# A gated two-layer block on eight cores: one pool of PSUM banks, attention in half-heads, row tiles on two engines, a new order of work

## The chip, the cores and the metric

One Trainium2 chip, all eight cores, each with its own four of 32 batches. No core talks to another. The metric is the device time of the slowest core in microseconds. A core has TensorE (matrix products, results only into the eight PSUM banks of 128 x 2 KB), VectorE and ScalarE (both read PSUM), GpSimd (does not read PSUM here) and SyncE, which here issues the DMAs. The engines run their own instruction streams and meet at semaphores.

## The reference, cut to what matters

```python
x = x + tanh(g_xattn[0]) * L0_xattn(layernorm(x), ctx, Wq, bq, Wk, bk, Wv, bv)
x = x + tanh(g_ffn[0])   * L0_ffn(layernorm(x), w1, b1, w2, b2)
x = x + tanh(g_xattn[1]) * L1_xattn(layernorm(x), ctx, ctx)
x = x + tanh(g_ffn[1])   * L1_ffn(layernorm(x), gate_w, lb_bias, w1, w2, cfc, cproj)
# L0_xattn: rows of the query scaled by ten steps s = 3.9*s*(1-s) of sigmoid(norm), and by a wave;
#   Q, K, V = projections; FFT over the 256 rows; times a filter;
#   out = Re IFFT( hamilton( hamilton(Qf, Kf), Vf ) )        quaternion products over 4 x 64 columns
# L0_ffn: rmsnorm, round(x*127/rowmax) @ ternary(w1) + b1, gelu (erf), the same with w2 and 1024 columns
# L1_xattn: 16 heads of 16, causal softmax(q k^T / 4) v
# L1_ffn: 8 experts, top 2 by gate, sigmoid weights; expert = relu(x w1^T)^2 w2^T; plus a shared one
```

x and ctx are 32 x 256 x 256 in float32.

## The kernel before, in words

Rows lie on partitions, two row tiles of 128 for each batch (`TILES`). Each batch goes through four stages:

- **a**: row statistics, the sigmoid and the ten logistic steps (`logistic`), keys transposed to `k_t` ("keys"), the discrete Fourier transform of the context ("ctx") and of the query ("dft") as products with a 256-column matrix, projections ("proj_kv", "proj_q"), and the Nyquist row of the spectrum, which is handled apart: 12 small transposes, then quaternion products of 64 x 4 numbers on GpSimd (`nyquist_products`).
- **f**: VectorE expands K, V and Q to matrices of sums ("kv_mat", "q_mat"), multiplies Q by K and the result by V (`hamilton(n, piece)`, n = 0 and 1, eight products of 128 x 256 each), forms the spectrum, TensorE transforms back ("inverse", four products with the spectrum and two with the Nyquist row), x1 is the residual sum. Then the feed-forward layer: "centre", GpSimd's chain to the scale K1, "int1" (scale and round on VectorE by adding `MAGIC`, cast to bf16), transposes, "ffn1", "gelu", "amax", GpSimd's chain to K2, "int2", transposes, "ffn2".
- **b**: attention. "qstats", "qpad" (a high and a low half-precision part of each query), transposes to `q_t`, twelve rounds of scores of 512 columns whose row maxima VectorE takes ("max0" to "max5", two rounds each); the maxima go into the padded query, which is transposed again ("shift"); twelve rounds of exponentials ("exp0" to "exp5": TensorE, ScalarE, then GpSimd masks the diagonal), "mix" (times v), "heads", "y", "moe" (transpose), "logits".
- **e**: nine experts (`ROUND`): "up" fills a bank, ScalarE applies relu into `relu_sb` and squares it, "down" fills another, VectorE adds it times the gate to the accumulator `xacc`.

`ORDER` is a list written out by hand, and every engine walks it and issues its own part of each step in that order. An engine never passes a step, so a wait holds all that stands behind it on that engine. Stages of different batches are interleaved by it: a of the next batch beside f, b of one batch beside f of the next, e beside both. Stage "p" prepares constants: the ternary weights of the feed-forward layer are made on the chip (sum of absolute values on VectorE, a product with ones, then three passes of 2048 columns for each weight on VectorE).

PSUM is split in rings: two banks each for a, f and b, and one each for up and down. A fill waits till the fill two before it in its ring is drained (`Ring.wait_free`). The scores of a pair of rounds are issued round by round; heads of one round lie in one half of the array's rows. GpSimd copies v out of the context into `v1_all`, and copies the sum before the experts into `xacc`. SyncE's queue carries all loads in order: x and ctx of batch 0, constants, the ternary weights, batch 1, late constants, batch 2, the expert weights, batch 3, then the stores.

## Time and profile before

| | us |
|---|---|
| median of 3 timed runs (lowest, highest) | 396.58 (395.83, 396.69) |
| profiled execution, slowest core (core 4): span | 402.1 |
| the same, fastest core (core 7): span | 391.9 |
| busy on core 4: TensorE / weight loads | 319.6 / 221.5 |
| VectorE / ScalarE / GpSimd | 242.0 / 160.5 / 127.6 |

The span runs from a core's first to its last instruction; the profile shows nothing else of that execution's time, so the span of its slowest core stands for it. Busy times of an engine are sums over its instructions; TensorE's records overlap, and their ends are modelled, so a busy TensorE is not one at its peak. The granted clock is a share of 2.4 GHz: 0.50 is the level of 1.2 GHz.

### The profile page before, as it was taken

What the parts mean: (1) busy time and instruction counts of PE and PEld (TensorE: products, weight loads), DVE (VectorE), ACT (ScalarE), POOL (GpSimd) and SP (SyncE); (2) the same over time, 40 slices, a digit from 0 to 9 for tenths busy, and PEclk for the clock granted to TensorE, in tenths of its full rate; (3) what the DMA queues carried; (4) which work ended last, traced back from release to release, by engine and by line L of the source; (5) the groups of instructions that cost most, each with busy time, mean ns of one, the idle gap of its engine ahead of it and who ended that gap; (6) DMA issues with size and microseconds to landing.
All of it is one profiled execution on the core that took longest, in us unless ns stands there. A gap on an engine that the chain in (4) does not pass through costs nothing.

```text
span 402.1 us, 5264 instructions; the slowest of 8 cores (391.9 to 402.1 us)
## 1 busy us (share of the span) xinstructions
PE 319.6 (79%) x1805; PEld 221.5 (55%) x1810; DVE 242.0 (60%) x620; ACT 160.5 (40%) x246; POOL 127.6 (32%) x365
## 2 busy tenths in 40 slices
PE   1750387637777899999998989999888898879995
PEld 1440152422334567856575666577667655558884
DVE  1389955569903866888544867994688461153322
ACT  2301015421272583412466545155654524622331
POOL 6005286324073570112471580425241101420000
PEclk9986557865556888887887799999999998998999
DMA  6997000000000000000000000000000000000000
GB/s 178 302 344 257 0 0 27 2 1 1 2 0 2 0 1 2 1 2 0 2 0 2 27 0 2 0 2 1 2 0 28 0 2 0 2 0 29 0 0 26
DMA packets 5963, 12.50 MB, mean 31 GB/s; under 512 B 1265, under 2 KB 4785, under 8 KB 5426
## 3 DMA queue, kind: packets, MB, share of 16 engines
q1 hardware_dynamic: 5938, 12.18, 9.6%
q8 instruction: 14, 0.23, 0.3%
q14 instruction: 11, 0.09, 0.1%
HBM read 11.13 MB, written 1.05 MB: 30 GB/s over the span
## 4 chain that ended last, share of the span: by engine, by line
PE 64%; DVE 19%; ACT 6%; issue 4%; POOL 3%; DMA 1%; SPq 0%; DVEq 0%; ACTq 0%; POOLq 0%
PE up L807 16%; PE down L816 16%; PE b L603 6%; PE a L653 3%; PE b L621 3%; PE f L708 3%; PE a L686 3%; DVE prod_sb L1201 3%; PE b L585 2%; DVE q_pad L1360 2%; PE f L748 2%; PE f L710 2%; PE b L644 2%; ACT probs L832 1%; PE f L732 1%
## 5 line engine op out<-in xcount | busy, mean ns | idle before, releaser
L807 PE MATMUL up<-y_t,moe_sb 128*128 128x256 f32 x288 | 76.3, 412 | 2.0 <-ACT relu_sb L941 1.7
L816 PE MATMUL down<-moe_sb,relu_sb 128*128 128x256 f32 x288 | 74.7, 405 | 1.5 <-DVE xacc L1436 1.5
L807 PEld LDWEIGHTS up<-y_t,moe_sb 128*128 128x128 f32 x288 | 56.9, 204 | 13.4 <-ACT relu_sb L941 2.6
L816 PEld LDWEIGHTS down<-moe_sb,relu_sb 128*128 128x128 f32 x288 | 56.3, 201 | 12.3 <-issue 4.0
L1436 DVE SCALAR_TENSOR_TENSOR xacc<-down,gate,xacc 128x256 f32<-128x256 f32 x64 | 27.9, 477 | 46.7 <-PE down L816 46.5
L941 ACT ACTIVATE relu_sb<-up 128x512 f32<-128x512 f32 x36 | 21.4, 595 | 73.2 <-PE up L807 73.2
L1080 POOL TENSOR_SCALAR_AFFINE_SELECT probs<-probs 128x256 f32<-128x256 f32 (+1 forms) x48 | 23.3, 507 | 63.8 <-ACT probs L832 63.1
L1360 DVE TENSOR_REDUCE q_pad<-b 128x2 f16<-128x512 f32 (+1 forms) x48 | 31.4, 692 | 6.5 <-PE b L603 6.0
L832 ACT ACTIVATE probs<-b 128x512 f32<-128x512 f32 x48 | 26.0, 592 | 9.4 <-PE b L603 9.2
L832 ACT ACTIVATE q_t<-b 128x1024 f16<-128x1024 f16 x16 | 15.5, 1021 | 30.9 <-PE b L644 30.9
L708 PE MATMUL f<-prod_sb,idft_sb 128*128 128x256 f32 x32 | 13.2, 553 | 13.4 <-DVE prod_sb L1222 13.4
L943 ACT ACTIVATE relu_sb<-relu_sb 128x512 f32<-128x512 f32 x36 | 22.7, 630 | 1.1
L1201 DVE TENSOR_TENSOR prod_sb<-mat_q,mat_kv 128x256 f32<-128x256 f32 x64 | 22.5, 416 | 0.1
L603 PE MATMUL b<-k_t,q_t 64*128 64x256 f16 (+1 forms) x128 | 22.0, 281 | 0.0
L603 PE MATMUL b<-q_t,k_t 64*128 64x256 f16 (+1 forms) x128 | 16.3, 277 | 6.3 <-ACT probs L832 4.4
L585 PE MATMUL b<-mask_sb,ident_sb 128*128 128x256 bf16 (+1 forms) x48 | 17.4, 362 | 4.6 <-DVE q_pad L1360 4.0
L1003 POOL TENSOR_TENSOR nyq_prod<-nyq 64x16 f32<-64x16 f32 x8 | 2.9, 360 | 52.3 <-ACT nyq L880 52.0
L832 ACT ACTIVATE k_t<-a 128x1024 f16<-128x1024 f16 x8 | 7.8, 1021 | 28.9 <-PE a L644 28.9
L644 PE MATMUL a<-identh_sb,k_pad 128*128 128x128 f16 x64 | 6.8, 292 | 14.4 <-DVE k_pad L1229 14.4
L644 PE MATMUL b<-identh_sb,q_pad 128*128 128x128 f16 x128 | 10.4, 247 | 9.5 <-DVE q_pad L1351 6.7
L1304 DVE SCALAR_TENSOR_TENSOR hid<-f,st,b_sb 128x512 f32<-128x512 f32 x16 | 11.2, 743 | 10.8 <-PE f L732 10.8
L686 PE MATMUL a<-wkv_sb,dc_t 128*128 128x512 f32 x32 | 16.5, 665 | 0.7 <-issue 0.7
(182 smaller groups left out, 539.9 us busy)
## 6 DMA issues: line engine op xcount, KB each, us to landing
moe_sb<-in_moe_t SPq DMA_DIRECT2D x2, 2304.0 KB, 18.0
probs<-in_w_t SPq DMA_DIRECT2D x2, 1024.0 KB, 10.6
x_all<-in_x SPq DMA_DIRECT2D x4, 256.0 KB, 10.5
ctx_all<-in_ctx_in SPq DMA_DIRECT2D x4, 256.0 KB, 6.3
out_x<-xacc SPq DMA_DIRECT2D x4, 256.0 KB, 2.2
wkv_sb<-in_wkv_t SPq DMA_DIRECT2D x1, 512.0 KB
b_sb<-in_b SPq DMA_DIRECT2D x1, 512.0 KB, 11.1
dft_sb<-in_dft SPq DMA_DIRECT2D x1, 256.0 KB, 5.0
```

What stands on the lines that cost most here:

```text
L585: mm(ps, ident16_sb[:], mask_sb[:].unsqueeze(1).broadcast_to([P, 2 if wide else 4, P]), start=True, stop=False, skip_group_check=True)
L603: last = mm(Bb.bank((kind, n))[:, i * w:(i + 1) * w], left[:, rows], right[:, cols], start=kind == "exp", stop=True, skip_group_check=True)
L644: last = nc.tensor.transpose(tp[:, c, t * 128:(t + 1) * 128], pad[:, at:at + 2, :].rearrange("p h j -> p (h j)"), identh_sb[:])
L686: last = mm(A.bank(key)[:, :], dc_t[:, m, kc * 128:(kc + 1) * 128], wkv_sb[:, m, :], start=m == 0, stop=m == 1)
L708: mm(o, idft_sb[:, part, c * 128:(c + 1) * 128], spec_out[:, part].rearrange("p c n -> p (c n)"), start=part == 0, stop=False)
L807: last = mm(up_ps[:, m * S:(m + 1) * S], moe1_sb[:, c, at + m * 128:at + (m + 1) * 128], y_t[:, c, u % BUFS, :], start=c == 0, stop=c == 1)
L816: last = mm(down_ps[:, t * 256:(t + 1) * 256], relu_sb[:, g % HIDDEN_BUFFERS, m, t * 128:(t + 1) * 128], moe2_sb[:, m, at:at + 256], start ...
L832: nc.scalar.activation(out_ap, in_ap, func, scale=scale).then_inc(ring.s_drained["act"], 1)
L1080: g.affine_select(out=diagonal, in_=diagonal, compare_op=ALU.is_ge, fill=0.0, base=0, pattern=[[0, len(chunks)], [1, 128]], channel_multip ...
L1201: last = v.tensor_tensor(prod[:, kind, k].rearrange("p (i j) n -> p i j n", i=2), left[:, l_part, column].unsqueeze(2).broadcast_to([P, 2, ...
L1360: drained(Bb, v.tensor_reduce(o, Bb.bank(("row_max", n))[:, :].rearrange("p (h k) -> p h k", k=w), AX.X, ALU.max, negate=True))
L1436: last = v.scalar_tensor_tensor(sums, down_ps[:, n * 256:(n + 1) * 256], w, sums, ALU.mult, ALU.add)
```

## The change

- **PSUM**: the eight banks form one pool. `place_fills` goes through the order and gives each fill of every stage the next bank in turn; a fill waits till the fill that last had its bank is drained (`wait_free`).
- **Hamilton products**: (QK)V becomes Q(KV). New stage "k" on VectorE ("kv_mat", "kv_re", "kv_im") makes `key_value`; stage f keeps one product ("ham0" to "ham3").
- **Attention**: `ROUNDS` pairs the twelve rounds so that the first three pairs and the last three hold the lower and the upper eight heads. "shift", "query_T" and "mix" are split in two, one for each eight heads. A pair's score products alternate between its two rounds, and so between the two halves of the array's rows.
- **Row tiles on two engines**: of "centre", "int1" and "int2" VectorE does row tile 0 and ScalarE row tile 1. The rounded values stay float32 with `MAGIC` added, are transposed as float32, and the drain subtracts `MAGIC` and casts; "int2_T" has four fills instead of two. GpSimd's chains to K1 and K2 shrink to three instructions; the rest (`quant_cols`) is on VectorE. For batches 1 to 3 "query" is on ScalarE.
- **Statistics**: batches 1 to 3 have their statistics, sigmoid and logistic steps together as one group; batch 0's logistic steps move from VectorE to GpSimd.
- **Ternary weights**: the sums, the rounding and the last pass go to ScalarE, VectorE keeps one clipping pass for each weight.
- **Copies**: `v1_all` is loaded by DMA in pieces of 16 numbers (`load_values`, eight loads); `xacc` and `xw_all` are gone, the sums stay in `x_all`.
- **Inverse**: the wait for the Nyquist result stands before the product that reads it.
- **Order**: new, with 15 steps "spin": two products of 128 x 512 in bf16 each, into bank 7, that nobody reads.

```diff
+def place_fills():
+    fills, spins_end = [], 0
...
+    bank, before, latest = {}, {}, {}
+    at = 0
+    for n, fill in enumerate(fills):
+        if n < spins_end and at == BANKS - 1:
+            at = 0
+        bank[fill], before[fill], latest[at] = at, latest.get(at), fill
+        at = (at + 1) % BANKS
 def attention_round(n):
-    r, g = n // 4, n % 4
-    return (g, [2 * r, 2 * r + 1], 256) if r < 2 else (g, [0, 1, 2, 3], 128)
+    if n < 8:
+        return [8 * (n // 4) + n % 4, 8 * (n // 4) + 4 + n % 4], 256
+    return [8 * (n // 2 - 4) + n % 2 + 2 * i for i in range(4)], 128
+            if name == "kv_mat":
+                A.wait_drained(eng, it, ("proj_kv", 0))
+                A.wait_drained(eng, it, ("proj_kv", 1))
+                link(quaternion_matrices(eng, mat_kv, raw_kv))
+                return
+            part = 0 if name == "kv_re" else 1
+            products(eng, prod_kv[:, 0], key[:, 0], value[:, part])
+            link(products(eng, prod_kv[:, 1], key[:, 1], value[:, 1 - part]))
+            link(eng.tensor_tensor(prod_kv[:, 0], prod_kv[:, 0], prod_kv[:, 1], ALU.subtract if part == 0 else ALU.add))
...
+            def load_values(b):
+                if b >= BUFS:
+                    Bb.wait_full(sp, b - BUFS, ("mixed_T", 1))
+                for t in range(TILES):
+                    load(v1_all[:, b % BUFS, t, 0:H * (DK + 1)].rearrange("p (h j) -> p h j", h=H)[:, :, 0:DK],
+                         ctx_v[:, TILES * b + t, :].rearrange("p (h j) -> p h j", h=H), s_v1[b])
...
+                elif name.startswith("spin"):
+                    pe.wait_ge(s_ident_ready, 1)
+                    for _ in range(SPINS):
+                        mm(banks[BANKS - 1][:, :], ident16_sb[:], ident16_sb[:].unsqueeze(1).broadcast_to([P, 4, P]), start=True, stop=True)
...
+                for i in range(len(heads)):
+                    for n in ROUNDS[k]:
+                        h = attention_round(n)[0][i]
+                        half = slice(64 * (h % 2), 64 * (h % 2) + 64)
...
                     pe.wait_ge(s_ham, it + 1)
-                    pe.wait_ge(s_nyq, it + 1)
...
+                        if c == 0:
+                            pe.wait_ge(s_nyq, it + 1)
...
+                elif name == "sums":
+                    act.wait_ge(s_ternary_in, 32)
+                    for n in range(2):
+                        nc.scalar.activation(unread, ternary_in[:, 2048 * n:2048 * (n + 1)], ACT.Abs,
+                                             accum_out=wsum[:, n:n + 1]).then_inc(s_sums, 1)
...
+                elif name == "int2":
+                    act.wait_ge(s_dve_f, counts["dve_f"] * it + links_to_k2)
+                    nc.scalar.activation(hid[:, 1, :], hid[:, 1, :], ACT.Identity, scale=K2[:, 1:2],
+                                         bias=magic[:, 0:1]).then_inc(s_int2_act, 1)
...
+            def quant_cols(mx, k, sc, deq):
+                link_f(v.tensor_tensor(CL, mx, RR, ALU.mult))
+                link_f(v.tensor_scalar(CL, CL, 1e-5, None, ALU.max))
+                v.tensor_scalar(sc, CL, deq[:, 0:1], None, ALU.mult)
+                link_f(v.reciprocal(INV, CL))
+                link_f(v.tensor_tensor(k, R1, INV, ALU.mult))
```

The new order up to the first expert step:

```
w1 spin65
a0 stats
w1 spin50
p0 ident
a0 sig
w1 spin19
a0 keys ctx
p0 small
a0 proj_kv logistic0 logistic1 logistic2 query
k0 kv_mat kv_re kv_im
a0 dft proj_q
p0 sums
f0 q_mat
a0 nyquist
f0 ham0 ham1
p0 wsum
f0 ham2 ham3 spectrum inverse
p0 round0 round1 clip0 clip1 ternary0
a1 stats keys
f0 x1 centre
...
b0 query_T0 query_T1
w1 spin16
b0 max0 max1 max2
f1 ham1
a1 nyquist
w1 spin59
b0 max3 shift0 max4 exp0 max5 exp1 exp2
w1 spin66
b0 shift1
w1 spin55 spin12
b0 exp3 mix0 exp4 exp5
f1 ham2 ham3 spectrum inverse
b0 mix1
```

## Rows read from the trace of the kernel before

**Rows 1.** the page: share, clock and DMA in 40 slices, one DMA queue

```profile
PE 319.6 (79%) x1805; PEld 221.5 (55%) x1810; DVE 242.0 (60%) x620; ACT 160.5 (40%) x246; POOL 127.6 (32%) x365
...
PEclk9986557865556888887887799999999998998999
...
DMA  6997000000000000000000000000000000000000
...
q1 hardware_dynamic: 5938, 12.18, 9.6%
```

**Rows 2.** the cores: span and mean granted clock

```profile
core 2: 392.2 us, clock 0.895
...
core 4: 402.1 us, clock 0.838
```

**Rows 3.** stages of core 4: us, busy time of each engine (instructions), granted clock, DMA

```profile
85.00:126.00 41.00, 29.06 (x140) 13.52 (x144) 24.54 (x65) 12.79 (x19) 14.55 (x38) 0.50 0.01 1
...
147.00:232.00 85.00, 79.62 (x441) 55.91 (x442) 57.55 (x146) 40.71 (x62) 29.09 (x79) 0.79 0.01 4
...
232.00:338.00 106.00, 95.97 (x628) 69.65 (x630) 73.58 (x186) 51.08 (x79) 30.50 (x96) 1.00 0.01 3
```

**Rows 4.** the chain of waits in order of time: start us, us, what

```profile
47.23 2.04 PE f L708 x4
...
83.69 0.76 DVE bn_b L1179 x2
...
147.48 2.39 PE up L807 x8
...
396.49 1.98 PE down L816 x8
```

**Rows 5.** the timeline, start of the kernel: start us, us, engine, line

```profile
19.09 0.66 ACT L832 ACTIVATE raw_kv<-a,im_keep_sb 128x512 f32<-128x512 f32 x1
...
22.81 0.73 DVE L1249 TENSOR_SCALAR q_a<-x_all,mv_a,st 128x256 f32<-128x256 f32 x2
...
23.60 2.23 DVE L1120 TENSOR_REDUCE wsum<-probs 128x1 f32<-128x2048 f32 x1
...
31.47 1.23 DVE L1137 TENSOR_SCALAR w_q<-probs 128x2048 bf16<-128x2048 f32 x1
...
35.45 2.79 DVE L1201 TENSOR_TENSOR prod_sb<-mat_q,mat_kv 128x256 f32<-128x256 f32 x8
```

**Rows 6.** the timeline, GpSimd's scalar chains (two of them, first and last)

```profile
56.31 0.32 POOL L1056 TENSOR_SCALAR st_f<-mv_f 128x2 f32<-128x2 f32 x1 [1.08 <-DVE mv_f L1183]
...
61.37 0.22 POOL L997 TENSOR_SCALAR st<-st 128x2 f32<-128x2 f32 x1
...
63.06 0.19 POOL L513 TENSOR_SCALAR st<-st 128x2 f32<-128x2 f32 x1 [1.47 <-DVE st L1238]
...
70.92 0.19 POOL L520 TENSOR_TENSOR st<-st 128x2 f32<-128x2 f32 x1
```

**Rows 7.** the timeline, attention of batch 0

```profile
93.80 1.29 DVE L1360 TENSOR_REDUCE q_pad<-b 128x2 f16<-128x512 f32 x2
...
111.20 1.08 ACT L832 ACTIVATE probs<-b 128x512 f32<-128x512 f32 x2
...
118.01 1.08 ACT L832 ACTIVATE probs<-b 128x512 f32<-128x512 f32 x2 [0.28 <-PE b L603]
...
124.73 0.75 DVE L1281 SCALAR_TENSOR_TENSOR x_all<-f,tgain,x_all 128x512 f32<-128x512 f32 x1 [13.75 <-PE f L710]
```

**Rows 8.** groups by line: busy us, mean ns, idle before

```profile
L633 PE MATMUL b<-ident_sb,mixed_t 128*128 128x128 f32 x32 | 5.3, 320 | 0.7 <-ACT mixed_t L832 0.7
...
L741 PE MATMUL f<-ident_sb,int 128*128 128x128 bf16 x64 | 5.0, 232 | 3.0 <-DVE int L1316 2.9
...
L603 PE MATMUL b<-k_t,q_t 64*128 64x256 f16 (+1 forms) x128 | 22.0, 281 | 0.0
...
L603 PE MATMUL b<-q_t,k_t 64*128 64x256 f16 (+1 forms) x128 | 16.3, 277 | 6.3 <-ACT probs L832 4.4
```

More of the change, by code:

```diff
@@ L43 @@
 STEPS_F = {
-    "kv_mat": [], "q_mat": [],
-    **{f"ham{n}{piece}": [] for n in range(2) for piece in range(4)}, "spectrum": [],
+    "q_mat": [],
+    **{f"ham{piece}": [] for piece in range(4)}, "spectrum": [],
     "inverse": [("inverse", 0, "dve")], "x1": [],
@@ L175 @@
+f2 x1 centre
 b1 exp3
-e0 up7
-b1 exp4
 f2 int1
-e0 down6
+e0 down5 up7
 f2 int1_T
-b1 exp5
-e0 up8
-f2 ffn1_0
+b1 mix0 exp4 exp5
+f2 ffn1_0 gelu0
+e0 down6 up8
+b1 mix1
+f2 amax0 ffn1_1
 e0 down7
-f2 gelu0
-b1 mix
-f2 amax0 ffn1_1
 a3 keys
-f2 gelu1
 b1 heads
 a3 ctx
+f2 gelu1
+e0 down8
 f2 amax1
-e0 down8
-a3 sig
-f2 int2_cols
 a3 proj_kv
-f2 int2 int2_T
 b1 y moe
+f2 int2_cols int2
+k3 kv_mat kv_re
+f2 int2_T
+e1 up0 up1
+k3 kv_im
 f2 ffn2
 b1 logits
-e1 up0
+a3 query
 b2 qstats
-a3 logistic0
@@ L234 @@
-e1 down3
-b2 exp1
-e1 up5
-b2 exp2
-f3 inverse x1
-b2 exp3
-f3 centre
-e1 down4
-b2 exp4
-f3 int1
-e1 up6
-b2 exp5
-e1 down5 up7
+b2 exp3 mix0 exp4 exp5
+f3 spectrum inverse x1 centre int1
+e1 down3 up5 down4
 f3 int1_T
-b2 mix
+b2 mix1
 f3 ffn1_0 gelu0
 b2 heads
-e1 down6
-f3 amax0
-b2 y
-f3 ffn1_1
-e1 up8 down7
+e1 up6 down5 up7
+f3 amax0 ffn1_1 gelu1
+b2 y
+e1 down6 up8
+f3 amax1 int2_cols
 b2 moe
-f3 gelu1 amax1
+f3 int2
+e1 down7 down8
+f3 int2_T
 b2 logits
-e1 down8
-f3 int2_cols
-e2 up0 up1 rank
@@ L262 @@
-f3 int2
-e2 down0 gates
-f3 int2_T ffn2
-b3 qstats
-e2 up2
-b3 qpad
+f3 ffn2
+e2 up0
+b3 qstats qpad
+e2 up1 rank down0 gates up2
+b3 query_T0 query_T1
 e2 down1 up3
-b3 query_T
+b3 max0 max1 max2 max3
 e2 down2
-b3 max0
+b3 shift0
 e2 up4
-b3 max1
+b3 max4 exp0 max5 exp1 exp2
 e2 down3
-b3 max2
-e2 up5
-b3 max3 max4 max5
-e2 down4
-b3 shift exp0 exp1
-e2 up6
-b3 exp2
-e2 down5
-b3 exp3 exp4
-e2 up7
-b3 exp5
-e2 down6
-b3 mix heads
-e2 up8 down7
-b3 y moe
+b3 shift1
+e2 up5 down4
+b3 exp3 mix0 exp4 exp5
@@ new lines @@
+FILLS_OF = {"a": STEPS_A, "f": STEPS_F, "b": STEPS_B}
+def place_fills():
+    fills, spins_end = [], 0
+    for stage, it, step in SCHEDULE:
+        if step.startswith("spin"):
+            spins_end = len(fills)
+        elif stage in FILLS_OF:
+            fills += [(stage, it, f[:2]) for f in FILLS_OF[stage][step]]
+        elif step.startswith(("up", "down")):
+            fills.append((stage, it, (step.strip("0123456789"), int(step.strip("updown")))))
+        elif step == "wsum":
+            fills.append((stage, it, ("wsum", 0)))
+    bank, before, latest = {}, {}, {}
[5 more added lines that the diff above has]
+        at = (at + 1) % BANKS
+    return bank, before
@@ L317, in wait_drained, with stat_group, per_batch @@
         eng.wait_ge(self.s_drained[e], it * self.total[e] + sum(f[2] == e for f in self.fills[:j]) + 1)
-    def wait_free(self, eng, it, key):
-        n, banks = self.index[key], len(self.banks)
-        bank, n = n % banks, n - 1
-        while n % len(self.fills) % banks != bank:
-            n -= 1
-        if n >= 0:
-            self.wait_drained(eng, it, self.fills[n][:2])
-        elif not first(it):
-            self.wait_drained(eng, it - 1, self.fills[n][:2])
+STAT_GROUPS = (slice(0, 1), slice(1, B))
+def stat_group(it):
+    return 0 if it == 0 else 1
+def per_batch(columns, g):
+    n = STAT_GROUPS[g]
+    return columns.unsqueeze(1).broadcast_to([P, n.stop - n.start, TILES])
 def first(it):
@@ new lines, in scores @@
+                        if wide:
+                            ps = ps.rearrange("p (h c) -> p h c", h=2)[:, :, 128:256]
+                        else:
+                            ps = ps.rearrange("p (h c) -> p h c", h=4)
+                        mm(ps, ident16_sb[:], mask_sb[:].unsqueeze(1).broadcast_to([P, 2 if wide else 4, P]),
+                           start=True, stop=False, skip_group_check=True)
+                heads, w = attention_round(ROUNDS[k][0])
+                last = {}
+                for i in range(len(heads)):
+                    for n in ROUNDS[k]:
+                        h = attention_round(n)[0][i]
+                        half = slice(64 * (h % 2), 64 * (h % 2) + 64)
+                        queries, keys = q_t[half, h // 2, :], k_t[half, it % BUFS, h // 2, :]
+                        left, right = (queries, keys) if kind == "row_max" else (keys, queries)
+                        last[n] = mm(Bb.bank(it, (kind, n))[:, i * w:(i + 1) * w], left[:, rows], right[:, cols],
+                                     start=kind == "exp", stop=True, skip_group_check=True)
```

840 lines of the change are left out of this document (431 added, 409 removed).

## The prediction

> **What bounds the kernel now.** I read the page's first lines, then spans and clocks of the cores, then the stages in time, then the chain of waits in order of time, and last the timeline where that chain is not TensorE. The page says that TensorE is busy 79% of the span and that its granted clock is half, 1.2 GHz, in long stretches of the first third [rows 1]. The cores differ by clock: core 2 has 0.895 and 392.2 us, core 4 has 0.838 and sets the end with 402.1 us [rows 2]. In stages: from 85 to 126 us core 4 runs at 0.50 with TensorE at 29.1 of 41 us; from 147 to 232 at 0.79 with 79.6 of 85; from 232 to 338 at 1.00 with 96.0 of 106 [rows 3]. So from 147 us on TensorE is the bound, and before it something else. The chain of waits gives the borders: first inverse product 47.2, attention statistics of batch 0 83.7, first expert product 147.5, last 396.5 [rows 4]. The timeline shows who holds the first 125 us: VectorE (weight sums, ternary passes, Hamilton products), GpSimd's scalar chains between VectorE steps, and the round trips of attention through two PSUM banks [rows 5 to 7]. Whatever is cut there starts the dense part earlier, and that part does not care why.
>
> **The change part by part**, for core 4, in the profiled execution's span; the timed median of 396.58 lies 5.5 below that span, and I take the same 5.5 off at the end.
>
> *A, start to the first inverse (47.2 us).* On VectorE stood two sums of 2.2 us from 23.6 and three ternary passes up to 32.7, ahead of the query's drain [rows 5]. Sums, rounding and the last pass go to ScalarE, which has no work there after about 26 us; one clipping pass per weight is left on VectorE, after the spectrum. The key-value half of the Hamilton product no longer depends on the query, so it fills the time in which the query is transformed. It costs, at 0.35 us for each of 8 products (2.79 for 8 [rows 5]), 2.8, the matrices 1.5 and the sums 2.7, in all 7.0; it can start when ScalarE has drained the second key-value bank, at 19.75 before [rows 5] and about 1.3 later now, since the exponential comes ahead of k_pad on ScalarE: 21.1 + 7.0 = 28.1. The query: the logistic steps move to GpSimd, where the same chain lasts 63.06 to 71.11, 8.1 us [rows 6]; on VectorE it ended at 22.8 [rows 5]. But sig is now ahead of the keys and the chain begins near 9, so it ends near 17 and costs nothing while keys and context are on TensorE; if that cover failed it would be 3 us late at most. From q_a to the drained query the trace has 22.8 to 32.7, 9.9 us; from 20 that is 30. I take 29. Then matrices 1.0, eight products 2.8, sums 1.4, combination 0.9 (three double-width instructions for six), spectrum 0.9: 36.0. A = -11.2. Bounds: -14 if the query is there at 26, -6 if ScalarE's sums delay Nyquist past the second product. That wait stood before the whole inverse; now it stands after two of its products, some 2 us later, with one bank and nothing else of TensorE behind it that could run.
>
> *B, from the first x1 to the statistics of batch 0 (83.7).* GpSimd's chain from 56.3 to 61.6 (5.3 us [rows 6]) shrinks to three instructions, 1.4 us, and five VectorE ones at 0.2 to 0.25 each; with k_pad (0.7) moved in front: -3.4. The second such chain: -2.3. Half of each scaling goes to ScalarE and two casts disappear: -1.4. Against it: fp32 transposes, 166 against 78 ns each (busy over count [rows 8]) for 20, and four drains instead of two: +0.8. key-value work of batch 1 (5.2 us) is queued on VectorE between scaling and the ffn2 drain; transposes, drains and ffn2 cover all but 1.5. B = -4.8; bounds -8 and 0 (all 5.2 uncovered).
>
> *C, those statistics (83.7) to x1 of batch 1 (124.7): 41.0 us.* Now: normalised and padded queries 5.2; transpose and first drain 2.1; 12 reductions at 0.65 (1.29 for two [rows 7]) plus one Hamilton piece of 1.4, 9.2; last transpose and drain 2.9; three pairs of exponentials after it 3.5; the inverse at 2.4 GHz 3.0 (6.4 before at 1.2); a rest of 0.7 for the dummy products. That is 26.6. What goes: half of the Hamilton product, already done in A's manner; the wait of all heads for the last row maximum (half of the exponentials now run below the other half's maxima); the bubble per pair of exponentials, which start 1.36 us apart (111.20 to 118.01, six pairs) though ScalarE needs 1.08 [rows 7]. C = -14.4; bounds -20 (ScalarE's 12 exponentials and VectorE's reductions fully side by side) and -6 (clock and bubbles stay).
>
> *D, to the first expert product (147.5).* The same two GpSimd chains, partly under other work: -3, bounds -6 and 0.
>
> *E, the dense part.* Idle TensorE in [rows 3] is 5.4 + 10.0 us in 191; with a pool of eight banks a product no longer waits for the one drain behind it, and I take half, -8. A common pool can also add waits: a fill waits for the fill eight before it, whoever drains that. About 285 fills over 350 us are 1.2 us each, so eight are 10 us ahead, and VectorE's longest block (5.2 us) is below that: 0, with +8 as the other end. fp32 transposes in three batches: 3 x 20 x 0.088 = +5.3. The two copies of GpSimd that go, and the second half scaled on ScalarE, lie beside TensorE: 0. The score matmuls now alternate between the two halves of the array's rows, two heads of different halves one behind the other. Their records are busy 22.0 + 16.3 = 38.3 us [rows 8], three quarters of it here, 28.7; between no overlap and full overlap (-14) I take -5, since they are often short of drains. E = -7.7.
> By the Trainium skill, "TensorEngine Tiling (Array Packing)", Key Properties, different tiles load weights and multiply in parallel, for 64 rows up to twofold; by it the term would be the -14 and the sum 9 us lower.
>
> *F, the limited clock.* Core 4 stays at 0.81 until 232 us and is then at 1.00 under the same load [rows 3]. If it ends after the same time, about 15 us earlier, the dense part, which starts 33 us earlier, has some 22 us more of it at 19% less: +4. Bounds -10 (never limited) and +24.
>
> The loads of v as 64-byte pieces, 8 x 2048 packets, replace GpSimd's copy. The queue's packets took 9.6% of 16 engines' 402 us, 104 ns each [rows 1]; at that price a load of 128 packets per engine is 13 us, the first batch's two are there at about 67, behind the loads that now end at 40 (the DMA slices of 10 us [rows 1]), and are wanted at 88. Cost 0.
>
> Sum: -11.2 - 4.8 - 14.4 - 3.0 - 7.7 + 4.0 = -37.1; span 365.0, less 5.5: **359.5 us**.
>
> **The rivals.**
> 1. *Attention stays at 1.2 GHz in spite of the dummy products.* For it: 41 us at 0.50 though TensorE was busy 71% [rows 3]. Then inverse, transposes, mix and dummies take twice: 3.0 + 2.1 + 1.6 + 3, about +10: 369. It would leave VectorE's and ScalarE's part of C unchanged.
> 2. *The limit holds through the whole load.* 117 us from 215 on at 0.81 instead of 1.00, 90% of it TensorE's: x 0.23 = +24: 383. Against it: 1.00 from 232 to 338 with TensorE busy 91% [rows 3].
> That is what the Trainium skill says, "TensorE: Matmul & The Clock Gate", The HAM clock gate: a peak-current limiter takes a whole die to 13/16 from the third dense core on and holds it while the load lasts. This trace agrees with the level and not with the die or the duration.
> 3. *The dense part closes up.* All 15.4 us of idle time go and the halves overlap fully: -8 - 9: 342. For it: eight banks. Against it: up, down, ScalarE's square and VectorE's sum remain a chain.
> 4. *The head start is given back.* The later batches are held by VectorE or GpSimd, so that only about 5 us arrive: 391. Against it: VectorE is at 57.6 of 85 in the dense part [rows 3] and loses work.
> 5. *Slower: v arrives late.* Place: mix0 of batch 0 waits for the semaphore of its two 64-byte loads, behind it the experts. A packet of 0.19 us makes it wait (49 us for 256 packets per engine), one of 0.35 us eats the whole gain; at 0.37, 402. Against it: 104 ns is the mean of packets 30 times as large.
>
> **How the numbers follow.** Forecast 54%, own range 352 to 367; rival 1 17%, rival 2 8%, rival 3 14%, rival 4 4%, rival 5 3%. The range reaches from 340 (rival 3) to 382, rival 2's edge, with A's to C's weak ends inside. Faster by over 0.2% (about 0.8 us, what a measurement can tell from none): 0.95, all but rival 5 and a rest of rival 4; within: 0.01; slower: 0.04.
>
> **What would show it.** First inverse near 36 us, attention statistics of batch 0 near 67, x1 of batch 1 near 94, first expert product near 114, granted clock 1.00 or 0.81 and not 0.50 between 70 and 95. GpSimd's chain between mv_f and K1 no longer on the path. Wrong would be: the first expert product after 125; a wait of the mix for a DMA; more idle TensorE behind drains of another stage than the 15 us of before; or a dense part that takes longer than before from first to last expert product by over 10 us.

## The result and the profile after

The changed kernel takes 339.38 us (median of 6 executions, 327.80 to 340.57) where the kernel before takes 399.73 beside it (median of 6, 395.83 to 404.46). Undisturbed executions against undisturbed ones (327.80 and 328.05 against 395.83 to 396.69) give a ratio of 0.827, 95% interval 0.825 to 0.830: some 68 us less. The forecast was 359.5, range 340 to 382: the right side, and too high by 20 us, with the median 0.6 us under the range. The change that it was made from, -37.1 us, was worked out on the profiled cores, and there 402.1 became 337.6 us: -64.5. In some executions the cores of a die or a pair run at a lower clock for a while; below, the time of an experiment is that of its undisturbed executions, and windows are read on cores of like clock.

The page of after: share, granted clock, DMA, the first queue (answers to [rows 1]); then two cores (to [rows 2]):

```profile
PE 293.3 (87%) x1840; PEld 214.6 (64%) x1840; DVE 216.4 (64%) x575; ACT 184.2 (55%) x278; POOL 85.5 (25%) x260
...
PEclk9985577588888888888889999999999999999999
DMA  6999840000020000000003000000000000000000
...
q1 hardware_dynamic: 22450, 13.23, 14.8%
```

```profile
core 2: 326.3 us, clock 0.953
...
core 5: 337.6 us, clock 0.889
```

TensorE is busy 87% instead of 79%, and slices near the half clock are left only between 25 and 68 us. The queue carries 16,512 packets more (22,450 for 5,938), and its packets took 14.8% of 16 engines' 337.6 us, 799 us, where they took 9.6% of 16 times 402.1, 618 us: some 11 ns for each packet more, where I had priced 104.

Stages of core 5 (columns as in [rows 3]; the last one is DMA in GB/s):

```profile
85.00:114.00 29.00, 25.67 (x179) 14.37 (x176) 18.92 (x44) 17.86 (x30) 8.69 (x17) 0.81 0.10 10
114.00:177.00 63.00, 61.88 (x384) 46.64 (x387) 42.89 (x115) 36.39 (x59) 13.33 (x40) 0.81 0.01 1
177.00:337.00 160.00, 151.49 (x1016) 120.62 (x1008) 97.85 (x262) 85.87 (x137) 24.64 (x64) 1.00 0.04 9
```

Between 114 and 177 TensorE is idle 1.1 us of 63; before, 5.4 of 85.

The milestones, from the timeline of after (start us, us), which answer to [rows 4, 5, 7]: last products of the Hamilton step, first inverse product, the product that waits for Nyquist, fp32 transposes of the hidden integers, attention statistics of batch 0, x1 of batch 1:

```profile
27.65 2.79 DVE L565 TENSOR_TENSOR prod_sb<-mat_q,key_value 128x256 f32<-128x256 f32 x8
...
33.90 2.05 PE L817 MATMUL ps<-prod_sb,idft_sb 128*128 128x256 f32 x4 [4.58 <-issue]
...
37.13 1.22 PE L821 MATMUL ps<-nyq_out,alt_sb 64*128 64x256 f32 x2 [1.19 <-POOL nyq_out L1165]
...
62.05 3.62 PE L856 MATMUL ps<-ident_sb,hid 128*128 128x128 f32 x16 [6.46 <-DVE hid L1445]
...
69.19 0.75 DVE L1302 BATCH_NORM_STATS2 bn_b<-x_all 128x6 f32<-128x256 f32 x2
...
95.22 0.75 DVE L1404 SCALAR_TENSOR_TENSOR x_all<-ps,tgain,x_all 128x512 f32<-128x512 f32 x1 [4.92 <-PE ps L821]
```

and from its chain of waits the first expert product:

```profile
113.70 4.46 PE ps L921 x16
```

The forecast had 36, 67, 94 and 114: first inverse, statistics, x1 of batch 1, first expert product. So the head of the program came out as worked. The rest did not: from the first expert product to the end it takes 223.9 us on core 5 and took 258.1 on core 4 (143.98 to 402.1; the row at 147.48 in [rows 4] is not the first such product, that one starts at 143.98). The same on core 2, which is not limited in either trace, in one window each, before and then after (columns as above):

```profile
142.20:392.20 250.00, 219.26 (x1389) 162.59 (x1392) 151.02 (x384) 114.89 (x179) 69.87 (x202) 0.99 0.02 5
```

```profile
111.10:326.30 215.20, 204.73 (x1392) 162.14 (x1392) 140.85 (x379) 122.14 (x195) 39.10 (x104) 0.99 0.03 7
```

The dense part is 34.8 us shorter: 20.2 of them idle TensorE (30.7 to 10.5), 14.6 busy time. What is left to find is where these come from. The groups of TensorE in these windows, before and after (busy, mean ns, idle ahead):

```profile
L807 PE MATMUL up<-y_t,moe_sb 128*128 128x256 f32 x288 | 71.1, 390 | 3.2 <-ACT y_t L832 1.7 <-ACT relu_sb L941 1.5
...
L603 PE MATMUL b<-k_t,q_t 64*128 64x256 f16 (+1 forms) x96 | 14.3, 250 | 0.0
L585 PE MATMUL b<-mask_sb,ident_sb 128*128 128x256 bf16 (+1 forms) x36 | 11.5, 320 | 2.3 <-DVE q_pad L1360 2.0 <-ACT nyq L880 0.3
L603 PE MATMUL b<-q_t,k_t 64*128 64x256 f16 (+1 forms) x96 | 9.8, 246 | 2.9 <-ACT probs L832 1.6 <-ACT q_t L832 1.2
...
L741 PE MATMUL f<-ident_sb,int 128*128 128x128 bf16 x48 | 3.4, 219 | 2.0 <-DVE int L1316 2.0
```

```profile
L921 PE MATMUL ps<-y_t,moe_sb 128*128 128x256 f32 x288 | 68.2, 382 | 0.7 <-issue 0.7
...
L701 PE MATMUL ps<-mask_sb,ident_sb 128*128 128x256 bf16 (+1 forms) x36 | 8.2, 311 | 0.8 <-issue 0.8
...
L711 PE MATMUL ps<-k_t,q_t 64*128 64x256 f16 (+1 forms) x96 | 7.1, 246 | 0.0
L711 PE MATMUL ps<-q_t,k_t 64*128 64x256 f16 (+1 forms) x96 | 6.5, 244 | 3.1 <-DVE q_pad L1485 2.0 <-ACT q_t L962 1.1
L856 PE MATMUL ps<-ident_sb,hid 128*128 128x128 f32 x48 | 6.0, 275 | 1.2 <-DVE hid L1445 0.9 <-ACT hid L1036 0.3
```

The score products go from 24.1 to 13.6 us and the masks from 11.5 to 8.2 at the same count and nearly the same mean: their records overlap more. Two score passes for the row maxima in the timeline show how, first before, then after:

```profile
168.45 0.27 PE L585 MATMUL b<-mask_sb,ident_sb 128*128 128x256 bf16 x1
168.66 0.39 PE L603 MATMUL b<-k_t,q_t 64*128 64x256 f16 x2
168.98 0.28 PE L585 MATMUL b<-mask_sb,ident_sb 128*128 128x256 bf16 x1
169.20 0.39 PE L603 MATMUL b<-k_t,q_t 64*128 64x256 f16 x2
```

```profile
136.15 0.38 PE L701 MATMUL ps<-mask_sb,ident_sb 128*128 128x256 bf16 x2
136.47 0.39 PE L711 MATMUL ps<-k_t,q_t 64*128 64x256 f16 x4
```

Before, a mask product over all 128 rows stands between the two products of one half of the array and the two of the other; after, both masks come first, and four products of both halves take the 0.39 us that two took. By the Trainium skill, "TensorEngine Tiling (Array Packing)", Key Properties, different tiles can load weights and multiply in parallel; the trace agrees.

Only the passes for the row maxima have masks. Those of the exponentials (`q_t,k_t`) have none, and four of their products took 0.40 us in the kernel before too:

```profile
256.92 0.40 PE L603 MATMUL b<-q_t,k_t 64*128 64x256 f16 x4
```

Two of the runs below tell the two kinds apart. The old kernel with the eight banks in one pool, its masks still in between (core 0, behind its first expert product), then all of the new code in the old order, the masks first (core 2):

```profile
L629 PE MATMUL ps<-k_t,q_t 64*128 64x256 f16 (+1 forms) x96 | 14.6, 254 | 0.0
L629 PE MATMUL ps<-q_t,k_t 64*128 64x256 f16 (+1 forms) x96 | 7.7, 254 | 0.7 <-ACT q_t L858 0.7
```

```profile
L732 PE MATMUL ps<-k_t,q_t 64*128 64x256 f16 (+1 forms) x96 | 7.3, 252 | 0.0
```

The row maxima's products stay at 14.6 us with the pool alone and are at 7.3 with the masks first, in either order. The exponentials' fall on core 0 from 10.5 us (before) to 7.7 by the pool alone; TensorE's wait there for ScalarE to drain `probs`, 1.5 us before, is gone with it.

### The profile page after: what moved, and what is told of

Same layout as the page of the kernel before. It is cut to its first block, busy times and chain, and to the rows that moved or that the text cites. A ratio compares the mean times of both kernels' runs of the same rounds, so it can differ in the third digit from the quotient of the medians.

```text
span 337.6 us, 5229 instructions; the slowest of 8 cores (322.2 to 337.6 us)
## 1 busy us (share of the span) xinstructions
PE 293.3 (87%) x1840; PEld 214.6 (64%) x1840; DVE 216.4 (64%) x575; ACT 184.2 (55%) x278; POOL 85.5 (25%) x260
## 3 DMA queue, kind: packets, MB, share of 16 engines
q1 hardware_dynamic: 22450, 13.23, 14.8%
## 4 chain that ended last, share of the span: by engine, by line
PE 69%; DVE 9%; POOL 8%; ACT 6%; issue 4%; DMA 1%; SPq 1%; POOLq 0%; DVEq 0%; ACTq 0%
PE ps L921 18%; PE ps L930 18%; PE ps L729 4%; DVE q_pad L1485 3%; PE ps L761 3%; PE ps L752 3%; PE ps L711 3%; PE ps L817 3%; PE ps L856 3%; PE ps L863 2%; PE ps L796 2%; PE ps L786 2%; PE ps L821 2%; PE ps L844 2%; POOL st_a L531 1%
## 5 line engine op out<-in xcount | busy, mean ns | idle before, releaser
L921 PE MATMUL ps<-y_t,moe_sb 128*128 128x256 f32 x288 | 71.7, 396 | 0.7 <-issue 0.7
L930 PE MATMUL ps<-moe_sb,relu_sb 128*128 128x256 f32 x288 | 71.2, 393 | 0.0
L921 PEld LDWEIGHTS ps<-y_t,moe_sb 128*128 128x128 f32 x288 | 55.9, 198 | 9.1 <-issue 1.2
L930 PEld LDWEIGHTS ps<-moe_sb,relu_sb 128*128 128x128 f32 x288 | 55.6, 197 | 9.1 <-issue 1.1
L1560 DVE SCALAR_TENSOR_TENSOR x_all<-ps,gate,x_all 128x256 f32<-128x256 f32 x64 | 28.0, 479 | 33.9 <-PE ps L930 33.7
L1096 ACT ACTIVATE relu_sb<-ps 128x512 f32<-128x512 f32 x36 | 21.5, 596 | 45.1 <-PE ps L921 45.1
L1485 DVE TENSOR_REDUCE q_pad<-ps 128x2 f16<-128x512 f32 (+1 forms) x48 | 29.8, 690 | 3.4 <-PE ps L711 3.3
L962 ACT ACTIVATE probs<-ps 128x512 f32<-128x512 f32 x48 | 24.8, 607 | 1.8 <-PE ps L711 1.8
L962 ACT ACTIVATE q_t<-ps 128x1024 f16<-128x1024 f16 x16 | 16.1, 1026 | 15.4 <-PE ps L752 15.4
L796 PE MATMUL ps<-wkv_sb,dc_t 128*128 128x512 f32 x32 | 16.0, 648 | 0.8 <-ACT dc_t L962 0.8
```

Of the source, the lines that this page charges most:

```text
L796: last = mm(A.bank(it, key)[:, :], dc_t[:, m, kc * 128:(kc + 1) * 128], wkv_sb[:, m, :], start=m == 0, stop=m == 1)
L921: last = mm(up_ps[:, m * S:(m + 1) * S], moe1_sb[:, c, at + m * 128:at + (m + 1) * 128], y_t[:, c, u % BUFS, :], start=c == 0, stop=c == 1)
L930: last = mm(down_ps[:, t * 256:(t + 1) * 256], relu_sb[:, g % HIDDEN_BUFFERS, m, t * 128:(t + 1) * 128], moe2_sb[:, m, at:at + 256], start ...
L962: nc.scalar.activation(out_ap, in_ap, func, scale=scale, bias=bias).then_inc(ring.s_drained["act"], 1)
L1096: nc.scalar.activation(hidden, banks[BANK["e", u, ("up", k)]][:, :], ACT.Relu).then_inc(s_relu, 1)
L1485: drained(Bb, v.tensor_reduce(o, Bb.bank(it, ("row_max", n))[:, :].rearrange("p (h k) -> p h k", k=w), AX.X, ALU.max, negate=True))
```

## The experiments

### Which part of the change: single parts undone

**The banks split as before** (changed kernel, nothing else):

```diff
+RINGS = {"a": (0, 1), "f": (2, 3), "b": (4, 5), "up": (6,), "wsum": (6,), "down": (7,)}
...
-        at = (at + 1) % BANKS
+        ring = RINGS[fill[2][0] if fill[0] in "ep" else fill[0]]
+        at = ring[count.get(ring, 0) % len(ring)]
```

> The changed kernel with the banks split as before: two each for stages a, f and b, one for up, one for down (order, halves, tiles, dummy products as changed). Theory 1, the pool of eight banks took the idle time out of the dense part (30.7 us of idle TensorE on core 2 before, 10.5 after): undisturbed runs at 345 to 352 us against 328, first expert product near 115, dense part some 20 us longer. Theory 2, the idle time went because VectorE and GpSimd have less to do and the order was redone, and banks matter little: 328 to 333 us.

Measured: 425.8 us (425.79 to 426.14), ratio to before 1.076: 98 us over the changed kernel, slower than before and far above both expectations. On core 6 the first expert product starts at 132.6 us and 291.7 us follow; on core 2 of after it was 111.2 and 215.1. The clock between 80 and 115 us is at the half level:

```profile
80.00:115.00 35.00, 24.52 (x149) 11.37 (x148) 11.07 (x22) 10.61 (x17) 10.06 (x31) 0.50 0.01 1
```

The new code and order in the old banks are worse than the old ones in them.

**The pool alone, in the old kernel and its order** (`bank = n % 8` over all fills in order of issue, and each fill waits for the drain of the fill eight before it):

> The kernel before with one thing changed: the eight banks form one pool, given out in the order of work (old order, old Hamilton products, everything else old). Theory 1, the pool is worth what the split cost in the changed kernel only because the new order leans on it; the old order was laid out for two banks per stage: 388 to 396 us against 396. Theory 2, the rings bind in any order: 350 to 375 us.

Measured: 401.2 and 401.3 us in two of six executions, 402.1 to 403.3 in the others, ratio 1.014, outside both expectations. But in the profiled one all eight cores had the 0.81 clock for a while: cores 0 and 1 from 74 to 234 us, as in the trace of before, the other six from some 227 to 387 us. Core 0 and then core 4 in those stretches (the 0.75 and 0.79 are means, with some time at the half level):

```profile
74.00:234.00 160.00, 139.36 (x813) 93.50 (x814) 108.24 (x274) 74.08 (x112) 66.71 (x200) 0.75 0.01 3
```

```profile
227.00:387.00 160.00, 153.24 (x830) 113.15 (x832) 82.92 (x211) 64.21 (x103) 29.27 (x73) 0.79 0.01 4
```

Like with like the pool alone is worth much. Cores 0 and 1, limited at the same time in both kernels, took 400.2 and 399.8 us before and take 384.9 and 385.1 with the pool, 15 us less: on core 0 the first expert product starts at 137.55 instead of 144.45, and 247.4 us follow it instead of 255.8. Over the six executions the cores with a mean clock of 0.89 or more take 375 to 381 us, where the cores of before take 391 to 394 at 0.88 to 0.90. The time of the slowest core shows none of it, because there the low clock falls on a part in which TensorE is busy 153 of 160 us. Why it comes that late on those cores no run shows.

**Heads of different halves in turn** (here one bank's heads after the other's):

```diff
-                for i in range(len(heads)):
-                    for n in ROUNDS[k]:
+                for n in ROUNDS[k]:
+                    for i in range(len(heads)):
```

> The changed kernel, but the score products of a pair of rounds are issued round by round, so the two halves of the array's rows don't alternate. Theory 1, the overlap of the halves is a real cut of TensorE's work (busy time of the score products fell from 24.1 to 13.6 us in the dense part of core 2): 338 to 342 us. Theory 2, the products were waiting for drains anyway and the overlap is hidden: 328 to 331 us.

Measured: 328.1 us (327.28 to 328.57): no effect. Nor does it undo the overlap: its groups are busy 7.2 and 6.6 us as in after. So it is not the turn of the heads that lets the row maxima's products overlap. What is left, with 14.6 us in the pool with the masks in between and 7.3 in the old order with the masks first, is above all the place of the masks; that was not tried by itself.

**Dummy products left out** (all `spin` steps):

> The changed kernel without the 15 steps of dummy products (their bank joins the pool from the start). Theory 1, they hold the granted clock at 1.00 through the attention of batch 0: without them 0.50 there for 20 to 40 us and 336 to 345 us. Theory 2, the denser order alone holds the clock and the dummies only cost their 6 us or nothing: 322 to 329 us. On cores with the 0.81 clock: if the dummies at the start trigger it, it begins later than at 17 us and ends later than at 177 us.

Measured: 330.7 us (330.06 to 331.06), 2.7 more. **Dummy products in the old kernel** (11 pairs around the attention of batch 0):

> The kernel before with eleven pairs of dummy products ahead of and in the row maxima and first exponentials of batch 0 (up to 2 x 0.43 us each at 1.2 GHz, in place of idle TensorE where there is some). Theory 1, the clock there falls because TensorE is idle between the pairs, and with it at 1.00 that stretch of 41 us shortens by 4 to 8 us: 388 to 393 us. Theory 2, that stretch hangs on VectorE and ScalarE, the clock is worth nothing or the dummies cost as much as they give: 394 to 400 us.

Measured: 395.1 us, against 394.9 to 396.0 of before; its cores' mean clock is 0.896 to 0.925 and that of before 0.88 to 0.895. A higher clock that brings nothing in the time of the slowest core; that attention waits for drains there is my reading, and no run tried it.

**Both row tiles on VectorE again** (`centre`, `int1`, `int2`: ScalarE's second tile goes to VectorE):

> The changed kernel with both row tiles of centre, int1 and int2 on VectorE. Theory 1, ScalarE's share shortens only the latency-bound front (A to D): 0.4 + 0.4 + 0.8 us each for two batches, 330 to 332 us. Theory 2, VectorE is what the dense part hangs on, so all four batches pay: 333 to 337 us.

Measured: 326.8 to 327.2 us, ratio 0.826 [0.825, 0.828]. Both expectations missed: without the sharing the kernel is 1 us faster, so the sharing is worth nothing.

**Nyquist wait ahead of the whole inverse:**

```diff
+                    pe.wait_ge(s_nyq, it + 1)
...
-                        if c == 0:
-                            pe.wait_ge(s_nyq, it + 1)
```

> The changed kernel with the wait for the Nyquist result back ahead of all three inverse products. In the profile of after the first two inverse products run at 33.90 to 35.9 us and the third starts at 37.13. Theory 1: the two products (2 us at the low clock) go behind that wait in every batch; only in batch 0 is nothing else to do, so 1 to 2 us longer, 329 to 330. Theory 2: the start hides it too, 328.

Measured: 327.1 and 327.9 us. The first inverse product starts at 36.0 us in the mean of the eight cores (34.9 to 36.9) instead of 34.5 (33.3 to 35.4), and the end does not move by a measurable amount.

**Keys' and values' products no longer ahead of the query** (`k0 kv_mat kv_re kv_im` behind `a0 dft proj_q` and `p0 sums`):

> The changed kernel with the matrices and products of K and V of batch 0 issued behind the transform and projection of Q, as late as the Q products that follow them, so that nothing of them runs ahead. Theory 1 (term A, the head start of K times V, sits on the path to the first inverse): the first inverse product goes from 33.9 to 38 to 41 us and the kernel takes 4 to 7 us longer, 332 to 335. Theory 2 (GpSimd and VectorE wait for the K and V projection and have finished before Q is there either way): within 1 us of 328.

Measured: 329.0 to 330.1 us; first inverse product at 37.3 in the mean of the cores (36.3 to 38.5). The head start is worth 2.8 us at its place and about 2 at the end, less than the first expectation and more than the second.

**Preparation of the weights ahead of the Hamilton products:**

```diff
+a0 dft
+p0 sums wsum round0 round1 clip0 clip1 ternary0
 k0 kv_mat kv_re kv_im
-a0 dft proj_q
-p0 sums
+a0 proj_q
...
-p0 round0 round1 clip0 clip1 ternary0
```

> The changed kernel with the preparation of the ternary weights (sums, rounding, clipping) issued in one piece ahead of the matrices and products of K, V and Q of batch 0, about where the kernel before has it, instead of around and behind them. Theory 1 (of the 20 us between the first inverse in the old order, 54.1, and in the new one, 33.9, most is this preparation on VectorE, ScalarE and GpSimd ahead of the products): first inverse at 42 to 50 us and 6 to 14 us longer in all, 334 to 342. Theory 2 (the preparation runs while the engines wait for the projections; the wait for Q sets the first inverse): first inverse within 3 us of 33.9, 327 to 331 us in all.

Measured: 337.2 us, 9 more; first inverse product at 45.9 in the mean of the cores, 11.4 later, and first expert product at 121.8 on core 4. VectorE waits for the weight sum and the two roundings, with the products of keys and values queued behind; its timeline:

```profile
26.32 0.16 DVE L1256 TENSOR_SCALAR wscale<-ps 128x2 f32<-128x2 f32 x1 [7.41 <-PE ps L682]
...
30.89 1.23 DVE L1263 TENSOR_SCALAR probs<-probs 128x2048 f32<-128x2048 f32 x1 [0.76 <-ACT probs L952]
32.03 0.42 DVE L556 TENSOR_TENSOR mat_kv<-raw_kv 128x256 f32<-128x256 f32 x1
```

In after that last instruction starts at 19.3. This placement is the largest piece of the head among those tried.

### How much pool

**Two banks for attention, one pool of five for the rest** (`"b": (4, 5)`, all others `(0, 1, 2, 3, 6)`):

> The changed kernel with two banks of its own for attention (stage b) and five shared by all other stages. Theory 1, the attention pairs are what needs the pool: with two banks a second pair of rounds can't be issued ahead, and most of the 98 us that the split into rings cost come back: 385 to 425 us. Theory 2, it is the experts' single banks that cost: 330 to 345 us here.

Measured: 411 to 413 us in five executions and 441.0 in a sixth; cores that were not limited 394 to 398: 70 over the changed kernel. (Bank 7 holds only the dummy products here, so seven banks work.) **One bank for the up products, one for down, six for the rest:**

> The changed kernel with one bank for up and one for down, and a pool of six for stages a, f and b. Theory 1, attention is what needs the pool: 328 to 340 us. Theory 2, the experts' single banks cost: 380 to 425 us.

Measured: 351.2 and 351.5 us, 23 more, between the two expectations. **The pool cut to six, all shared** (`at = (at + 1) % 6`):

> The changed kernel with its pool cut from eight banks to six, everything still shared in the order of issue. Theory 1 (what the order needs is depth: the distance in fills between a bank's use and its next use): between the pool of eight (328) and the split rings (426), 345 to 365 us. Theory 2 (what counts is that one pool is shared at all, not how deep): 328 to 335 us.

Measured: 328.6 and 328.7 us. Six shared banks do what eight do; six and two apart don't. It is the sharing, not the number.

### The order

**All of the new code in the old order** (each old step replaced by the new ones that do its work; no dummy products):

> The changed kernel with all its new code (pool of eight, K times V first, half-head score products, shared row tiles, new preparation of the weights) but its steps in the written order of the kernel before, mapped step by step, and without the dummy products; to be read against the changed kernel without dummy products (330.7 us). Theory 1 (the pool gives only what the order lets it): most of the 35 us of the dense part come back, 365 to 390 us. Theory 2 (the shorter code, above all the score products and the weight preparation, gives the gain and the order only a few us): 335 to 345 us.

Measured: 392.9 us; cores that were not limited 384 to 391. First inverse product at 54.1, first expert product at 142 to 143, 247 us behind it. The new code alone, pool and overlapping passes among it, takes some 3 us off, and less than the pool alone does: cores with a like clock take 375 to 381 us in the old kernel with the pool, and its first inverse product starts at 46.7 on core 2, where this version has 53.7. So either the rest of the new code or my mapping of its steps into the old order costs some 10 us here, 7 of them ahead of the first inverse; the runs do not tell which, and the gains of head and tail below are counted from this version. **New order up to the first expert product, old behind it:**

> The changed kernel without dummy products, in the changed order up to the first expert product and in the order of the kernel before (mapped) from there. The changed code in the old order reaches its first expert product at 142 to 143 us and takes another 247; in the new order 111 and 215. Theory 1 (the two halves of the order act separately): first expert product at 111, 247 us behind it, 357 to 362 us in all. Theory 2 (the end is late in the old order because its attention starts late, and an early start is kept to the end): 328 to 340 us.

Measured: 354.3 us (353.65 to 354.29). **The converse:**

> The converse: old order (mapped) up to the first expert product, new order from there, no dummy products. Theory 1 (separate): first expert product at 142, 215 us behind it, 357 to 361 us. Theory 2 (the dense part needs the lead that the new head gives it): the gain of the new tail is lost, 375 to 390 us.

Measured: 360.1 to 361.0 us. With the 392.9 of both old and the 330.7 of both new: the new head takes off 39 us alone, the new tail 32, both together 62. They act mostly apart (39 and 32 would be 71). The tail by windows: 237 us in the old order, 213.5 in the new one, both behind the new head.

**New head, old tail, split banks:**

> As the version with the new head and the old tail (354.3 us, first expert product at about 111 to 115, 237 us behind it), also without the pool: the banks split as in the kernel before (two each for the Q/K/V stage, the feed-forward stage and the attention, one each for the up and down products). The dummy products stay out in both. Theory 1 (the pool serves the new tail only; the old tail was written for the split banks): the part behind the first expert product stays within 8 us of 237, and what is longer is in the head; 352 to 368 us. Theory 2 (the pool serves the new head as well, or the old tail too): 370 us or more, with the head's share of it shown by where the first expert product stands.

Measured: 411.9 to 413.0 us. First expert product at 134.4 (with the pool 114.8), 275.9 us behind it (with the pool 237). The new head needs the pool, and the old tail as I mapped it uses it too.

**The old order with each batch's attention in the new order's blocks**, placed where the last of a block's steps stood:

> The changed code in the old order, with one thing of the new order: the steps of a batch's attention (query transposes, score passes, exponentials, mixing) stand in the new order's blocks of one to five steps, where the old one has them one by one between products. Against the same in the old order alone (392.9 us; 386 to 390 on undisturbed cores). Theory 1 (what the pool lets the new order do is to issue attention in blocks, and that is where the 33 us of the dense part come from): 360 to 370 us. Theory 2 (it is where each batch's attention stands among the experts, and how the experts spread over it, not the blocks): 382 to 392 us.

Measured: 399.0 us; cores that were not limited 391 to 395: worse than the old order by some 5 us, 1 to 2 of them behind the first expert product, and outside both expectations. **The new order with its tail's blocks dissolved**, one or two steps at a time between the experts that follow:

> The changed kernel without dummy products (330.7 us), its order behind the first expert product changed in one thing: the attention steps of a batch, which stand in blocks of two to five, are spread one or two at a time between the expert and feed-forward steps that follow them. Theory 1 (the blocks are what the tail gains by): 345 us or more. Theory 2 (the place of each batch among the experts gives it, as the old order in blocks showed from the other side): 328 to 335 us.

Measured: 353.8 us (353.17 to 354.46), 23 more than without dummy products: all that the new tail had won. The waits of TensorE in the dense part (total us, times, longest), of after on core 2 and then of this version:

```profile
PE ps L711 <- DVE q_pad L1485: 2.0, 3, 1.6
PE ps L752 <- DVE k_pad L1344: 1.6, 1, 1.6
PE ps L711 <- ACT q_t L962: 1.1, 1, 1.1
PE ps L856 <- DVE hid L1445: 0.9, 1, 0.9
```

```profile
PE ps L727 <- ACT q_t L978: 8.4, 4, 3.9
PE ps L745 <- POOL probs L1233: 7.7, 2, 4.1
```

TensorE waits for the drain of the query transposes ahead of the exponentials' products, and for GpSimd's masking ahead of the mix: links in one batch's chain (row maxima, shifted queries, exponentials, mix). The two waits are 16 of the 23 us. My reading of them, argued and not tried: a block issues all passes that are ready at once, and the stretch of other products behind it is what the next link's drains, reductions and masking finish under. Spread, the last pass of a link is issued late and its successor soon behind it. The two runs speak against each other only at first sight: dissolving the blocks of the new tail costs all its gain, putting blocks into the old order brings none. So in the new order the blocks, or the earlier issue that they bring, are needed, and they do not suffice. What the second condition is stays open: the old order in blocks has gaps of one to three other steps behind most blocks too, and no run varied the length of the gap, or the place of a batch among the experts, alone. (The spread version also issues attention steps later, so delay and spreading are not told apart.)

## Why the prediction was right and wrong

**The head, A to D.** Forecast -33.4 us, measured 143.98 - 113.70 = -30.3.
- A: 47.2 to 33.9, -13.3 for -11.2. The query was drained and biased at 26.7, not 29. The order of the pieces holds: weights aside 11.4 us (a_weights_first), keys and values ahead 2.8 (a_kv_late).
- B: 36.5 us became 35.3, -1.2 for -4.8. From x1 to the first of the sixteen transposes of the hidden integers it was 53.62 to 78.25 and is 41.54 to 62.05, 24.6 to 20.5 us, where the chains, the scaling and the uncovered key-value work were put at -5.6 together. From those transposes to the statistics it was 5.4 us and is 7.1, +1.7 and not +0.8: at the half clock the 16 fp32 ones take 3.62 us, 226 ns each, where I had 166 by [rows 8], and 20 of them at my own 88 ns more are 1.8, not 0.8. And the wait for Nyquist inside the inverse takes 1.2 here.
- C: 41.0 to 26.0, -15.0 for -14.4. The best sized term in total; its parts were not taken apart. The clock is 0.81 (core 5) or 1.00 (core 2) and not 0.50, so rival 1 is dead; the dummy products account for 2.7 us at the end.
- D: 19.3 to 18.5, -0.8 for -3.0, the 147.48 of [rows 4] having been read as the first expert product, which it is not.

**E, the step that failed: the price of the dense part, in which the new order stood at nothing.** Forecast -7.7, measured -34.8 on core 2. Three of its sub-terms were too small. (1) Idle TensorE: [rows 3] ends at 338 us, so I counted 15.4 us idle where the whole dense part of core 4 has 24.6 (core 2: 30.7), and I let half of it go; 20.2 went. I gave it to "a pool of eight banks", and for the pool alone the -8 is about right: in the old kernel it takes 8.4 us off this part (255.8 to 247.4 on core 0). That was partly luck, as only 5.0 of them are idle time (23.9 to 18.9) and the rest is busy time. But the pool is not what closed the gaps (old order with pool and all new code: 247 us, 30 of it idle); it permits the order that did. I had priced the order behind the first expert product at nothing. (2) The halves of the array: -5 taken, -10.5 for the scores and -3.3 for the masks measured, the -14 of the upper end. Of the 10.5, 7.2 are the row maxima's passes and 3.3 the exponentials'. I had looked at the turn of heads, which does nothing, and not at the mask product between the halves. (3) The experts' products: 142.2 to 138.1 us busy, mean 390 to 382 and 387 ns, -4.1, not foreseen. Against these the fp32 transposes, +3.0 for +5.3. And the common pool's wait for another stage's drain, 0 to +8, was 0.

How (1) and (2) add can't be said from the busy time: the overlap is in the old order too, where idle time takes its place. What is shown is 24 us for the order of the tail behind the new head, 32 behind the old one, both with the pool and counted from my mapping of the old order.

**F, the limited clock.** Forecast +4. The sums without it are 34.2 on the limited pair of cores (4 before, 5 after) and 34.8 on core 2: +0.6. It begins 55 us earlier than before, which I had not foreseen. The granted clock in narrow windows, before on core 4 and after on core 5, where it falls and where it rises:

```profile
72.00:73.00 1.00, 0.95 (x4) 0.89 (x5) 1.00 (x1) 1.00 (x2) 0.85 (x2) 0.93 0.00 0
...
232.00:233.00 1.00, 0.62 (x9) 0.45 (x9) 1.00 (x4) 0.40 (x2) 0.83 (x5) 0.98 0.00 0
```

```profile
18.00:20.00 2.00, 1.58 (x7) 1.37 (x7) 0.97 (x3) 1.16 (x2) 0.00 (x0) 0.85 1.03 323
...
178.00:180.00 2.00, 2.00 (x10) 1.62 (x8) 1.41 (x2) 1.04 (x2) 0.00 (x0) 0.92 0.46 44
```

It held some 160 us both times, from 73 and from 18 us on. So less of it fell on the dense part (65 us, before 88), and the loss against core 2 in that part is the same, 8.7 us and 8.1, since TensorE is now hardly idle under it.

**The rivals.** Rival 2 (the limit through the whole load) is refuted: the clock rises at 179 us with TensorE busy 151.5 of the next 160. The Trainium skill, "TensorE: Matmul & The Clock Gate", The HAM clock gate, has a whole die limited for as long as the load lasts; here cores 4 and 5 were, while 6 and 7 of the same die had a mean clock of 0.953 and 0.961, and it ended under load. In another of the six executions all four cores of that die had 0.883 to 0.889. Rival 3 (the dense part closes up, 342 us) is nearest to what happened, though 327.9 is another 14 us below it, and I gave it 14% because I held the chain of up, square, down and sum against it. That chain waits no longer: the groups of up and down products have 0.7 us of idle time ahead of them where they had 5.2. Rivals 4 and 5 are dead: the head start of 30 us is kept in full, and the mix waits for no DMA.

**Of what would have shown me wrong**, none came: the first expert product is before 125 us, no wait for v, less idle time, and a shorter dense part. All these guards stood on the slow side; none of them asked what I would see if the gain were larger.

## What to carry to other kernels

- An order of issue and its buffers are one design. Here the old banks with the new code and order cost 98 us over the changed kernel, the shared banks in the old kernel give a core 11 to 17 us and the slowest core nothing, and the whole change gives 68. An experiment on the order alone would have rejected it, and one on the banks alone, read by the slowest core, would have rejected them.
- Issue the ready passes of a dependent chain together, with other products behind them, and not one by one between products: spread, the same steps cost 23 us here. Sharing six banks is enough for it; reserving two for a stage is not.
- When idle time of the bounding engine is a term, take it over the whole stage to its last instruction and ask of an order written anew what each gap was waiting for, rather than giving half of the gaps to the resource that was added.

## What of the hardware was not expected

- The 0.81 clock ended about 160 us after it began: 73 to 232 us (before), 18 to 178 (after), 74 to 234 and 227 to 387 (two sets of cores of the old kernel with the pool). After the rise at 178 TensorE was busy 151.5 of 160 us. In the profiled execution of after it took two cores of a die and not the other two.
- 16,512 more packets, all but 128 of them the 64-byte ones, added 182 us to the 618 us that the queue's packets took of the 16 engines before: some 11 ns each, against 104 ns in the mean before.
- 64-row products of both halves of the array overlap fully also where two of one half precede two of the other (0.40 us for four, in a_scores_in_turn); with a 128-row product between the pairs they did not (0.39 us for two).
